# Query projection ahead of the values, and weight remainders, roundings and zero products moved, in a gated linear attention block

**Trace summary.** How to read it: one execution, slowest core, us unless ns; L and a number is a source line. 1 busy time by engine, 2 the same in 40 slices (tenths; PEclk the granted TensorE clock), 3 DMA queues, 4 the chain that set the end, 5 groups by cost and what they waited for, 6 DMA issues and landing times.

```text
span 83.0 us, 1519 instructions; the slowest of 8 cores (81.4 to 83.0 us)
## 1 busy us (share of the span) xinstructions
PE 73.4 (88%) x566; PEld 60.9 (73%) x566; DVE 48.9 (59%) x116; ACT 40.3 (49%) x99; POOL 32.0 (39%) x55
## 2 busy tenths in 40 slices
PE   4999994999906999999999999999998899999950
PEld 4979882759605777899989989988996785573530
DVE  1746699077996069978106982068999974030270
ACT  1524202997502976993161020997538309819200
POOL 5540666207783800391195000399008438100000
PEclk9999999999995559999999999999999999999999
DMA  0929999970000000000000000000000000000033
GB/s 4 268 44 193 355 334 330 313 229 17 0 0 0 0 0 4 0 0 0 8 4 0 0 0 0 8 4 0 0 0 0 0 8 0 0 0 0 0 119 133
DMA packets 3063, 4.93 MB, mean 59 GB/s; under 512 B 480, under 2 KB 1904, under 8 KB 3056
## 3 DMA queue, kind: packets, MB, share of 16 engines
q1 hardware_dynamic: 2880, 4.79, 19.1%
q10 hardware_dynamic: 176, 0.05, 0.3%
HBM read 4.31 MB, written 0.52 MB: 58 GB/s over the span
## 4 chain that ended last, share of the span: by engine, by line
PE 70%; DVE 11%; ACT 9%; issue 5%; POOL 1%; ACTq 0%; POOLq 0%
PE bank L897 9%; PE bank L719 8%; PE bank L672 6%; PE bank L673 5%; PE bank L674 5%; PE bank L807 5%; PE bank L875 4%; PE bank L765 3%; ACT hidden L382 3%; PE bank L884 3%; ACT xn_own L337 3%; PE bank L820 2%; PE bank L783 2%; PE bank L892 2%; PE bank L709 2%
## 5 line engine op out<-in xcount | busy, mean ns | idle before, releaser
L897 PE MATMUL bank<-zeros 128*128 128x128 f32 x54 | 8.2, 316 | 1.1 <-POOL zeros L249 1.1
L897 PEld LDWEIGHTS bank<-zeros 128*128 128x128 f32 x54 | 7.7, 229 | 1.4 <-POOL zeros L249 1.1
L601 DVE SCALAR_TENSOR_TENSOR gate<-bank,rrms,gate 128x128 f32<-128x128 f32 x16 | 4.5, 344 | 4.5 <-POOL rrms L310 4.4
L355 ACT ACTIVATE gate<-bank 128x512 f32<-128x512 f32 x4 | 2.4, 597 | 6.3 <-PE bank L674 6.3
L495 DVE TENSOR_TENSOR_SCAN after<-one,soft 128x512 f32<-128x512 f32 x2 | 5.0, 2545 | 0.5 <-ACT soft L347 0.5
L364 ACT ACTIVATE hidden<-bank 128x128 f32<-128x128 f32 x16 | 4.2, 287 | 2.3 <-PE bank L820 2.3
L579 DVE COPY_PREDICATED probs<-causal,bank 128x512 f32<-128x512 uint32 x4 | 2.6, 724 | 4.6 <-PE bank L783 4.6
L268 POOL TENSOR_TENSOR wg_lo<-wg,wg_hi 128x1024 fp32r<-128x1024 f32 x1 | 2.9, 2862 | 5.9 <-DVE wg_hi L457 5.9
L347 ACT ACTIVATE soft<-bank,neg_bias 128x512 f32<-128x512 f32 x4 | 2.5, 684 | 4.4 <-PE bank L709 4.4
L382 ACT ACTIVATE soft<-bank,pack 128x256 f32<-128x256 f32 x8 | 3.2, 476 | 2.9 <-PE bank L875 2.9
L672 PE MATMUL bank<-wv_hi,xT_own_hi 128*128 128x512 f32 x8 | 4.2, 521 | 0.0
(11 more groups left out here) (177 smaller groups left out, 207.5 us busy)
## 6 DMA issues: line engine op xcount, KB each, us to landing
x_pre<-x_pre_dram SPq DMA_DIRECT2D x4, 128.0 KB, 4.5
x_own<-x_own_dram SPq DMA_DIRECT2D x2, 256.0 KB, 7.0
wv<-wv_dram SPq DMA_DIRECT2D x1, 512.0 KB, 8.1
wg<-wg_dram SPq DMA_DIRECT2D x1, 512.0 KB, 9.4
wo<-wo_dram SPq DMA_DIRECT2D x1, 512.0 KB, 10.0
v<-v_dram SPq DMA_DIRECT2D x1, 512.0 KB, 11.1
out<-x_pre SPq DMA_DIRECT2D x4, 128.0 KB, 2.1
wk<-wk_dram SPq DMA_DIRECT2D x1, 256.0 KB, 5.3
```

The lines of the kernel that those rows point to most:

```text
L601: yj = dve.scalar_tensor_tensor(out=y[:, j, e], in0=banks[SCORE_BANK[pair][hh]][:, i * dv:(i + 1) * dv], scalar=rrms[:, j, 2 * m + hh:2 * ...
L897: mm(banks[WARM_BANK][:, 0:P], zeros[:, :], zeros[:, :], start=True, stop=True)
```

**Starting point.**

- time, median of 3 runs: 84.53 us (84.15 to 85.4)
- the profiled execution: its own time: 84.76 us
- its span on the slowest core: 83.0 us (cores: 81.4 to 83.0)
- TensorE busy: 73.4 us, 88%
- VectorE / ScalarE / GpSimd busy: 48.9 / 40.3 / 32.0 us
- chain that ended last: TensorE 70%, VectorE 11%, ScalarE 9%, issue 5%

**Computes.**

```python
q, k, v = x @ Wq, x @ Wk, x @ Wv                    # x: layernorm of the input, (4, 1024, 256)
gk = log_sigmoid(x @ gk_w1 @ gk_w2 + gk_b2) / 16    # gates, through a rank of 16
# 4 heads, chunks of 64 tokens; b is the cumulative sum of gk inside a chunk
qg = q * exp(b) * scale
kg = k * exp(-b)
o  = qg @ H + (qg @ kg.T * causal) @ v
H  = exp(b_last).T * H + (k * exp(b_last - b)).T @ v
o  = o / rms(o) * g_norm_w * silu(x @ Wg)
x  = x + o @ Wo
x  = x + (gelu(layernorm(x) @ U1 @ V1 + b1) @ U2 @ V2 + b2)
```

**Change tried.**

- The load of wq is issued ahead of wv's, and the query projection stands ahead of the values on TensorE; the values now use banks 0 and 1 in turn.
- wq is rounded on VectorE instead of ScalarE; wv is rounded on ScalarE behind the prefix' softplus instead of ahead of it.
- GpSimd writes wq's remainder first, and wv's once both prefix scans are done; its second fill of `probs` with zeros waits for the sixteen own scans.
- `warm_up` runs 7 and 6 times around the spread of w2, where it ran 12 and 12 times; VectorE normalises the first two prefix tiles ahead of w2's remainder.
- The order of ScalarE's exponentials, roundings and value copies changes, and VectorE scales wo after `decayed`.

```diff
--- before.py
+++ after.py
@@ -178,7 +178,7 @@
         W2_BANK, LOW_BANK = 1, (2, 2)
         Z_BANK = ((0, 1), (0, 1))
         KPRE_BANK, K_BANK, Q_BANK = (3, 4), (7, 6), (2, 5)
-        V_BANK = (2, 5, 0, 1)
+        V_BANK = (0, 1, 0, 1)
         KH_TOK_BANK, XK_BANK, STATE0_BANK = (3, 4), 0, 0
         G_BANK = (1, 0, 1, 0)
         K_TOK_BANK, KV_BANK = (3, 4), (3, 4)
@@ -229,8 +229,8 @@
             load_prefix(3)
             load_own(0)
             load_own(1)
+            load("wq", raw["wq"][:, :, :], wq_d)
             load("wv", raw["wv"][:, :, :], wv_d)
-            load("wq", raw["wq"][:, :, :], wq_d)
             load("wg", raw["wg"][:, :, :], wg_d)
             load("wo", raw["wo"][:, :, :], wo_d)
             load("u1", u1[:, :, :], u1_d)
@@ -285,12 +285,14 @@
             weight_lo("wk")
             norm_scale(OWN, (0, 1), 1)
             norm_scale(OWN, (2, 3), 2)
+            weight_lo("wq")
+            pool.wait_ge(after_done, MC)
             weight_lo("wv")
-            weight_lo("wq")
-            pool.memset(probs[:, 1, :, :, :], 0.0).then_inc(probs_zero, 1)
             pool.wait_ge(xn_hi, 1)
             pool.tensor_tensor(flat(xn_split[1][:, :, :]), flat(xn[PRE][:, :, :]), flat(xn_split[0][:, :, :]).bitcast(F32),
                                ALU.subtract).then_inc(xn_lo, 1)
+            pool.wait_ge(cum_done, 2 * NT * MC)
+            pool.memset(probs[:, 1, :, :, :], 0.0).then_inc(probs_zero, 1)
             weight_lo("wg")
             pool.wait_ge(enb_done, MC)
             pool.wait_ge(eb_done, MC)
@@ -399,11 +401,10 @@
             take_low(PRE)
             take_xT(OWN, 0)
             take_xT(OWN, 1)
-            weight_hi("wv")
             act.wait_ge(neg_done, 1)
             soft_gates(PRE)
             take_low(OWN)
-            weight_hi("wq")
+            weight_hi("wv")
             soft_gates(OWN)
             act.preload_act_table_set("exp_and_others")
             act.wait_ge(after_zero, 1)
@@ -413,13 +414,21 @@
             take_values(0)
             take_values(1)
             act.wait_ge(after_zero, 2)
-            for m in range(MC):
+            def growths(m):
                 act.wait_ge(cum_done, 2 * NT * (m + 1))
                 act.activation(enb[:, m, :, :], cum[:, m, :, :], ACT.Exp, scale=1.0 / GATE_NORM).then_inc(enb_done, 1)
                 act.activation(eb[:, m, :, :], cum[:, m, :, :], ACT.Exp, scale=-1.0 / GATE_NORM).then_inc(eb_done, 1)
-                act.wait_ge(kh_tok_ps, m + 1)
-                act.activation(flat(kh_tok[0][:, 2 * m:2 * m + 2, :]), banks[KH_TOK_BANK[m]][:, :], ACT.Copy).then_inc(kh_tok_hi, 1)
-                take_values(2 + m)
+
+            def keys_to_tokens(b):
+                act.wait_ge(kh_tok_ps, b + 1)
+                act.activation(flat(kh_tok[0][:, 2 * b:2 * b + 2, :]), banks[KH_TOK_BANK[b]][:, :], ACT.Copy).then_inc(kh_tok_hi, 1)
+
+            growths(0)
+            keys_to_tokens(0)
+            take_values(2)
+            keys_to_tokens(1)
+            growths(1)
+            take_values(3)
             act.preload_act_table_set("silu_and_others")
             act.wait_ge(xk_ps, 1)
             act.activation(flat(xk[:, :, :]), banks[XK_BANK][:, :], ACT.Copy).then_inc(xk_done, 1)
@@ -509,10 +518,10 @@
             norm_moments(PRE, (0, 1))
             dve.wait_ge(w1_hi, 1)
             dve.tensor_tensor(w1_split[:, :, :, R:], w1[:, :, :, R:], w1_split[:, :, :, R:].bitcast(F32), ALU.subtract).then_inc(w1_lo, 1)
+            norm(PRE, (0, 1), 1)
             dve.wait_ge(w2_hi, 1)
             dve.tensor_tensor(w2_split[LOW:2 * LOW, :], banks[W2_BANK][LOW:2 * LOW, 0:DK], w2_split[LOW:2 * LOW, :].bitcast(F32),
                               ALU.subtract).then_inc(w2_lo, 1)
-            norm(PRE, (0, 1), 1)
             norm_moments(PRE, (2,))
             norm_moments(PRE, (3,))
             rest_xT(PRE, (0,))
@@ -523,6 +532,7 @@
             rest_xT(PRE, (1,))
             norm_shift((0, 1), 1)
             norm_shift((2, 3), 2)
+            weight_hi("wq")
             low_rest(PRE)
             rest_xT(OWN, (0, 1))
             dve.wait_ge(consts, 1)
@@ -543,7 +553,6 @@
                                   ALU.mult, ALU.mult).then_inc(wo_scaled, 1)
 
             weight_hi("wg")
-            scaled_output()
 
             def decayed(m):
                 dve.wait_ge(k_ps, m + 1)
@@ -634,6 +643,7 @@
             keys_rest()
             for m in range(MC):
                 decayed(m)
+            scaled_output()
             mask(0)
             mask(1)
             first_state()
@@ -897,10 +907,10 @@
                     mm(banks[WARM_BANK][:, 0:P], zeros[:, :], zeros[:, :], start=True, stop=True)
 
             pe.wait_ge(zeros_done, 1)
-            warm_up(12)
+            warm_up(7)
             pe.wait_ge(consts, 2)
             spread_w2()
-            warm_up(12)
+            warm_up(6)
             transpose_tokens(PRE, 0)
             warm_up(3)
 
@@ -925,21 +935,22 @@
             project_T_low("wk", OWN, K_BANK, k_ps)
             pe.wait_ge(soft_done[PRE], MC)
             gate_z(OWN)
-            project("wv", 0, V_BANK[0], v_ps)
-            project("wv", 1, V_BANK[1], v_ps)
-            pe.wait_ge(soft_done[OWN], 1)
-            project("wv", 2, V_BANK[2], v_ps)
-            pe.wait_ge(kh_done, MC)
-            for b in range(2):
-                to_tokens(lambda m, j: tile(kh, m, j), KH_TOK_BANK[b], (2 * b, 2 * b + 1), kh_tok_ps)
-            pe.wait_ge(soft_done[OWN], 2)
-            project("wv", 3, V_BANK[3], v_ps)
-            pe.wait_ge(v_done, 2)
             project_T_high("wq", OWN, Q_BANK, 0)
             project_T_high("wq", OWN, Q_BANK, 1)
             project_T_rest("wq", OWN, Q_BANK, 0)
             project_T_rest("wq", OWN, Q_BANK, 1)
             project_T_low("wq", OWN, Q_BANK, q_ps)
+            pe.wait_ge(soft_done[OWN], 1)
+            project("wv", 0, V_BANK[0], v_ps)
+            pe.wait_ge(soft_done[OWN], 2)
+            project("wv", 1, V_BANK[1], v_ps)
+            pe.wait_ge(kh_done, MC)
+            for b in range(2):
+                to_tokens(lambda m, j: tile(kh, m, j), KH_TOK_BANK[b], (2 * b, 2 * b + 1), kh_tok_ps)
+            pe.wait_ge(v_done, 1)
+            project("wv", 2, V_BANK[2], v_ps)
+            pe.wait_ge(v_done, 2)
+            project("wv", 3, V_BANK[3], v_ps)
             pe.wait_ge(v_done, 3)
             prefix_xk()
             pe.wait_ge(v_done, 4)
```

**Forecast.** Ahead of the attention, the prediction took the kernel as bound by TensorE's 2.88 us stall on VectorE's prefix scans and the half clock after it. Gains of 2.6 + 2.7 + 0.6 = 5.9 us gave 78.6 us, range 77.2 to 81.0.

**Effect.** New time over old: 0.934, so faster.

The changed kernel takes 79.22 us (median of 4 runs, 78.5 to 79.88) against 84.43 us before (84.15 to 85.4). The ratio is 0.934, 95% interval 0.925 to 0.944, so it is faster by some 5.6 us. The profiled execution took 79.88 us; its core 2 was alone behind the others (78.2 us against 76.3 to 76.8) because its tokens landed late. Medians are over all runs of a kernel; ratios leave out runs in which one die showed a lower clock and runs over 1.5% longer than the kernel's fastest, of which the profiled one here is one.

A forecast was written before the change was run, and what follows sets the result against it.

The forecast's parts named there:

- The stall shrinks because GpSimd's traffic slows the scans: TensorE's 2.88 us wait before the gates' second low-rank product falls under 0.6 us; both scans 5.01 to about 3 us.
- The clock stays up, worth 2.7 us: After the stall, TensorE no longer falls to half clock, giving back about 2.7 us over some 13 products.
- wv's remainder is ready behind the query projection: GpSimd's delayed wv remainder, 2.4 us, is ready behind TensorE's query projection of 2.8 us.
- The front gives 0.6 us, bound by a token transfer at 8.1 us: VectorE's remainder of the first transposed tokens starts up to 0.68 us earlier, bounded by a token transfer landing at 8.1 us.
- the half clock in the front: Fewer zero products drop TensorE to half clock early and scans stay slow by length: about 86 us; slower: 0.03.
- The sum: Terms of 2.6, 2.7 and 0.6 us make 5.9 us, all on the chain that sets the end.
- ScalarE's rounding of wv behind the softplus: The rounding (1.05 us) no longer precedes the softplus feeding the prefix scans, so they start 0.6 us earlier.

The follow-up runs named there:

- the run with the front put back: Changed kernel with 12 and 12 zero products around w2's spread again and VectorE writing w2's remainder ahead of the first two normalised tiles; 79.68 us.

**Why the prediction was nearly right, and where its terms were off.**

The forecast was 78.6 us, by 5.9 us less; the measured time is 79.22 us, 5.2 us less by medians and 5.6 by the ratio. **The main cause is that VectorE's two prefix scans no longer wait for GpSimd's weight remainders: they take 2.34 us instead of 5.01 us on every core.** With GpSimd's order of before put back in the changed kernel (and wv rounded ahead of the softplus, which that needs) the scans took 5.01 us on the median core and the kernel 84.16 us; with that same order, and only the scans' factor of ones moved to PSUM, they took 2.34 us and the kernel 79.19 us.

- *The stall shrinks because GpSimd's traffic slows the scans.* Right in cause. The forecast took about 3 us for both scans, from scans of 64 elements scaled up; it was 2.34 us, and the stall of 2.88 us went entirely, where the forecast's gain of 2.6 us would have left 0.3. The 1.6 us that it read for wq's remainder were already lengthened by a scan; it takes 1.28 us when none runs. "Slowed by traffic" was too loose: scan and remainder take turns. Before, the first scan ended 1.08 us after the first remainder, the second remainder 1.06 us after that scan, the second scan 1.08 us after that remainder, while a scan alone takes 1.17 us. Zeros written by GpSimd beside a scan cost neither anything (2.34 us for both scans, 0.95 us for the zeros). The Trainium skill, "SBUF — State Buffer", section "Who interferes with whom", says that a VectorE instruction with two SBUF inputs contends with a GpSimd instruction that reads SBUF, not with one that only writes it. The run with ones in PSUM and the one with zeros beside the scans agree: 2.34 us for the scans in both.
- *The clock stays up, worth 2.7 us.* Right in kind, too large for most cores. The forecast read the price from the profiled core, where half clock lasted three slices: from own gates to scores that core took 17.52 us, the others 16.2 to 16.4, and the changed kernel 14.70. So the term was 2.8 us on one core and about 1.65 us on the seven others. The same stall does not even cost the clock each time: in the run with GpSimd's order put back three cores of eight lost none after stalls of 2.88 to 2.94 us, while two lost it after 2.38 and 2.51 us.
- *wv's remainder is ready behind the query projection.* Right, by 0.5 us: it ended at 26.43 us and the first value product started at 26.92. With values ahead of queries again, and GpSimd still delayed, TensorE waited 2.26 us there, lost its clock again on five cores of eight, and the kernel took 83.11 us. The two moves need each other; undoing either one lost most of the gain (4.9 us and 3.9 us of 5.2), so their shares do not add up.
- *The front gives 0.6 us, bound by a token transfer at 8.1 us.* This step failed. The scans start 1.45 us earlier on the median core (20.06 to 18.61 us), about 1.0 us of it from the front, since with 12 and 12 zero products they started at 19.62. The transfer was the bound on the profiled core of before only, where VectorE waited 0.39 us for it; on the seven others VectorE's long wait was 1.4 to 3.0 us for w2's spread. But the time saw little of it: the run with the front put back took 79.68 us, 0.46 us more, not separated from zero. Other things bound there. In the changed kernel one core's tokens landed at 9.3 us and made it the slowest (78.2 us). On five cores TensorE's second zero products, 2.93 us instead of 1.60, ran at half rate, so the half clock in the front that the forecast named as its worst risk came in part. It cost little, as the cores without it met another bound: there VectorE's normalisation of the next two prefix tiles ran into GpSimd's remainder of wk and took 1.73 to 1.90 us instead of 0.74. Which of these kept the gain of the median core from the slowest is not isolated.
- *The sum.* On the median core the gain is 5.95 us, about as forecast: the own gates' product comes 4.1 us earlier (the forecast had 2.6 for the stall and 0.6 for the front) and the stretch behind it is 1.65 us shorter (forecast 2.7); each is a difference of medians, so they need not add up to 5.95. Two errors of opposite sign cancelled, which is luck. The time, which follows the slowest core, gained somewhat less.

Open is why the same stall costs the clock on some cores and not on others; no run here isolates it. ScalarE's rounding of wv behind the softplus moves the scans' start by 0.9 us where the forecast had 0.6 (19.49 us with the rounding ahead of the softplus, 18.61 with it behind); what that is worth in time the two runs with it ahead (79.36 and 79.91 us) do not settle. The column of ones in PSUM was not run with the values still ahead of the queries, so what the new order on TensorE gives without GpSimd's delay is open too. The order of the loads, wq's rounding on VectorE and the later order on ScalarE stayed changed in every run; from the scores on, where the last of these would show, all kernels take 39.8 to 40.1 us.

**What to carry to other kernels.**

Where a VectorE operation takes longer than its size explains, look at what GpSimd ran at the same time and compare ends, not shares: here ends that followed each other by about a lone duration meant turns. Either move GpSimd's reading operations out of the way, and give TensorE other work to cover the delay, or take one of VectorE's two inputs from PSUM: here one column of ones there did as much as delaying GpSimd (79.19 us with it, 79.22 us with the delay). Look at casts and normalisations by the same test: they met GpSimd too, as the next section shows. Price a lost clock from several cores, not from the slowest one alone.

**What the runs showed of the hardware that was not expected.**

- A cast of 128x1024 on VectorE, 0.69 us alone, took 2.27 us when it started 0.68 us into GpSimd's 2.40 us remainder. The other way round, wv's remainder took 2.84 us in the changed kernel, where it started 0.11 us behind that cast, and the cast kept its 0.69 us: the one that started first was not held up.
- A scan was let past a GpSimd operation that only writes; a cast was not. With the ones in PSUM this cast started beside GpSimd's fill with zeros, and on all eight cores it ended 0.54 to 0.56 us behind the fill (core 6 of that kernel):

```profile
22.52 1.36 DVE L543 CAST xn_pre_hi<-xn_pre 128x1024 fp32r<-128x1024 f32 x1
```

```profile
22.38 0.96 POOL L290 MEMSET probs<- 128x1024 f32 x1
```

- VectorE's normalisation of two prefix tiles, 0.74 us alone, took 1.73 to 1.90 us on three cores of the changed kernel, beside GpSimd's remainder of wk. On all eight cores, in the kernel before as in the changed one, it ended 0.14 to 0.48 us behind that remainder.
- A broadcast column counted as a full input here: the ones are one element per partition, and the scan still waited for GpSimd over it, 5.01 us against 2.34 us with the column in PSUM.
- The granted clock in the records read 1.00 in the first 8 us on cores whose zero products took 0.24 us a record, twice the later 0.12. There that column did not show what the durations show.
